# Padding in memory behind each block of 128 runs instead of behind each run

### What does this kernel compute?

```python
# x is 8192 x 256, adj is 8192 x 8192, W is 256 x 256, all float32
h = maximum(layernorm(x), 0)
adj_hat = adj + eye(8192)
d = 1 / sqrt(adj_hat.sum(axis=1))
out = x + ((d[:, None] * adj_hat * d[None, :]) @ h) @ W.T + b
```

### What was edited?

The host no longer puts 64 floats (256 bytes) behind each run, but 8,192 floats (32 KB) behind each block of 128 runs, in `adj_rows` and `adj_cols` alike. A block of either array takes 1,081,344 bytes in memory as before. The runs of a block follow one another without a gap. `x_rows` is laid out without padding before and after.

```diff
-PAD = 64
+PAD = 8192
...
             def cols_of(pair):
-                return adj_cols[pair][:, 0:2 * OWN].rearrange("p (a n) -> p a n", a=2)
+                return adj_cols[pair, 0:P * 2 * OWN].rearrange("(p a n) -> p a n", p=P, a=2)
+
+            def rows_of(tile, i):
+                return adj_rows[tile, i, 0:P * CHUNK].rearrange("(p n) -> p n", p=P)
...
-                sp.dma_start(chunk_of(n), adj_rows[tile, first // CHUNK, :, first % CHUNK:first % CHUNK + width]
+                sp.dma_start(chunk_of(n), rows_of(tile, first // CHUNK)[:, first % CHUNK:first % CHUNK + width]
                              ).then_inc(landed(n)[0], 16)
...
-        rows = np.pad(rows, ((0, 0), (0, 0), (0, 0), (0, PAD)))
-        cols = np.pad(cols.reshape(TILES // 2, P, 2 * OWN), ((0, 0), (0, 0), (0, PAD)))
+        rows = np.pad(rows.reshape(FT, N // CHUNK, P * CHUNK), ((0, 0), (0, 0), (0, PAD)))
+        cols = np.pad(cols.reshape(TILES // 2, P * 2 * OWN), ((0, 0), (0, PAD)))
```

### Where does the old version spend its time?

One profiled execution on the slowest core, in us unless ns is written; L12 is line 12 of the kernel. 1 busy time (PEld: TensorE's weight loads), 2 busy tenths in 40 slices (PEclk: granted clock), 3 DMA queues, 4 the chain that ended last, 5 costly groups with the idle time before them and its releaser, 6 DMA issues.

```text
span 845.9 us, 2989 instructions; the slowest of 8 cores (835.6 to 845.9 us)
## 1 busy us (share of the span) xinstructions
PE 357.1 (42%) x618; PEld 154.7 (18%) x618; DVE 336.6 (40%) x477; ACT 258.8 (31%) x296; POOL 320.9 (38%) x403
## 2 busy tenths in 40 slices
PE   0352252243234422424334354335252425698646
PEld 0111021111011110111111111112121202243434
DVE  3234244234244343444334334334443444443545
ACT  1323223222232232233223333333333234433432
POOL 6453553542634374475642244134323422120000
PEclk9866666666765756757867775767667676799978
DMA  9999999999999999999999999999999999999993
GB/s 278 335 338 338 338 337 337 336 336 340 336 340 339 339 325 341 337 335 336 340 337 337 341 336 335 338 342 336 334 339 336 336 335 330 337 334 338 325 317 116
DMA packets 39332, 278.34 MB, mean 329 GB/s; under 512 B 4369, under 2 KB 4754, under 8 KB 5778
## 3 DMA queue, kind: packets, MB, share of 16 engines
q1 hardware_dynamic: 39314, 278.15, 97.8%
HBM read 277.09 MB, written 1.05 MB: 329 GB/s over the span
## 4 chain that ended last, share of the span: by engine, by line
DMA 86%; ACT 5%; issue 4%; DVE 2%; POOL 2%; PE 1%; SPq 0%; DVEq 0%; POOLq 0%
DMA chunk<-adj_rows 86%; ACT chunk L348 5%; DVE parts L413 1%; PE banks L534 1%; POOL lane_sums L312 1%; POOL lane_sums L311 1%; PE banks L521 0%; DVE x_own L465 0%; POOL h_own L296 0%; POOL root L336 0%; SPq L239 0%; DVE newton_row L419 0%; POOL rstd L270 0%; DVE stats L400 0%; DVE scale L434 0%
## 5 line engine op out<-in xcount | busy, mean ns | idle before, releaser
L475 PE MATMUL banks<-t_tiles,dh 128*128 128x512 f32 x416 | 295.5, 876 | 456.1 <-ACT dh L380 456.1
L413 DVE TENSOR_REDUCE parts<-chunk 128x1 f32<-128x2048 f32 (+1 forms) x114 | 256.4, 2249 | 270.4 <-DMA chunk<-adj_rows 270.4
L348 ACT ACTIVATE chunk<-chunk 128x2048 f32<-128x2048 f32 (+1 forms) x113 | 213.7, 1891 | 446.0 <-DMA chunk<-adj_rows 446.0
L475 PEld LDWEIGHTS banks<-t_tiles,dh 128*128 128x128 f32 x416 | 114.9, 290 | 635.0 <-issue 635.0
L336 POOL TENSOR_TENSOR root<-total,minus_half 128x1 f32<-128x1 f32 x56 | 31.0, 554 | 326.0 <-DVE total L458 325.7
L458 DVE TENSOR_REDUCE total<-parts 128x1 f32<-128x5 f32 (+1 forms) x56 | 8.9, 158 | 151.8 <-ACT chunk L348 151.7
L311 POOL TENSOR_TENSOR lane_sums<-lane_sums,t_tiles 128x1024 f32<-128x1024 f32 x28 | 65.6, 2342 | 8.3 <-DMA t_tiles<-adj_cols 7.8
L312 POOL TENSOR_TENSOR lane_sums<-lane_sums,t_tiles 128x1024 f32<-128x1024 f32 x28 | 65.7, 2345 | 2.2
L296 POOL TENSOR_SCALAR x_ring<-x_ring,meanvar 128x256 f32<-128x256 f32 x56 | 63.7, 1146 | 2.9
L291 POOL TENSOR_SCALAR var_eps<-meanvar 128x2 f32<-128x2 f32 x32 | 7.3, 228 | 150.7 <-DVE meanvar L404 150.5
L380 ACT ACTIVATE dh<-x_ring,scale 128x256 f32<-128x256 f32 x52 | 26.4, 508 | 119.8 <-DVE scale L434 119.8
(11 more groups left out here) (47 smaller groups left out, 109.1 us busy)
## 6 DMA issues: line engine op xcount, KB each, us to landing
chunk<-adj_rows SPq DMA_DIRECT2D x222, 1024.0 KB, 19.6
t_tiles<-adj_cols SPq DMA_DIRECT2D x28, 1024.0 KB, 20.3
x_ring<-x_rows SPq DMA_DIRECT2D x7, 1024.0 KB, 23.0
t_own<-adj_cols SPq DMA_DIRECT2D x4, 1024.0 KB, 22.4
chunk<-adj_rows SPq DMA_DIRECT2D x3, 512.0 KB, 13.5
x_own<-x_rows SPq DMA_DIRECT2D x1, 1024.0 KB, 26.1
out_rows<-x_own SPq DMA_DIRECT2D x3, 256.0 KB, 3.4
chunk<-adj_rows SPq DMA_DIRECT2D x1, 320.0 KB, 13.9
```

Source lines behind the costliest of these rows:

```text
L348: nc.scalar.activation(rows, rows, ACT.Copy, accum_out=parts[:, tile, i:i + 1]).then_inc(act_summed, 1)
L413: nc.vector.tensor_reduce(parts[:, tile, i:i + 1], chunk_of(n), AX, ALU.add).then_inc(dve_summed, 1)
L475: last = nc.tensor.matmul(m_ps[:, IH * f + k, :], features[:, P * f:P * f + P], t_of(tile)[:, BANK * k:BANK * k + BANK], start=start, stop ...
```

### How fast was the old version?

| what | before |
|---|---|
| time, median of 3 runs | 848.31 us |
| the profiled execution's own time | 848.01 us |
| its span on the slowest core (core 3) | 845.9 us |
| spans of the 8 cores | 835.6 to 845.9 us |
| read from memory by core 3, mean rate | 277.09 MB, 329 GB/s with the writes |
| busy: TensorE, VectorE, ScalarE, GpSimd | 42%, 40%, 31%, 38% |

### Did it help?

The edit hardly moved the run time (+0.16%).

Over 20 runs of each, the changed kernel took 849.54 us (848.09 to 850.96) and the kernel before 848.29 us (847.16 to 850.8): a ratio of 1.0016, 95% interval 1.001 to 1.0022. The time is the same within 0.3%; the interval puts the change at 0.10 to 0.22% slower, about 1.4 us.

The account below looks back on a forecast made before the run. The prediction took the input stream as the bound: 277.09 MB at about 338 GB/s is 820 us, with 26 us of slow first slices and tail. To the 848.3 us before it added 8 us: 856 us, range 826 to 884.

Parts of the forecast that it names:

- What bounds the kernel: Whole span: the input stream's rate sets the time, DMA being 86% of the chain; 1% of rate is about 8 us.
- Nothing but addresses changes: Chunk loads: no bytes, transfers or waits added or removed, packets unchanged; run k begins at 8,192k instead of 8,448k bytes.
- The cost of back-to-back runs: Chunk loads: engines starting at equal distances meet in memory more often, 1% of rate, 8 us; slower had chance 0.40.
- The way to the other side: Chunk loads: runs not straddling 8 KB boundaries read more efficiently, about 346 GB/s, 829 us; faster by over 0.3%, chance 0.32.

### Why was the prediction wrong?

**What bounds the kernel: right.** The prediction said that the time follows the rate of the input stream and nothing else. The chain is DMA for 86% before and after, the DMA engines are busy for nine tenths or more of every slice but the last in both, and one core alone, whose stream ran at 422 instead of about 340 GB/s, took 682.4 us instead of 834.44.

**Nothing but addresses changes: right.** It said that packets, bytes and waits stay. There are 39,332 packets of 278.34 MB before and after, with the same counts by size, and the chain that ended last has the same shares.

**The cost of back-to-back runs: wrong in size, and the step that failed.** The prediction put 1% of rate, 8 us, on engines that begin at equal, power-of-two distances and meet in memory more often. Measured, the whole change came to 0.16% of the time (0.10 to 0.22%), about 1.4 us: some six times less. Its sign came out as forecast, but no run shows that engines meet in memory, so the sign is luck as far as is known. No row carried that 1%. The rows at hand were the x loads, whose runs always stood back to back: they landed in 23.0 us, which fits the 20.3 us of an `adj_cols` load plus one queued megabyte of 3.1 us. A loss of 1% on one such megabyte would be 0.03 us, too little to see there. The prediction ruled out a gross loss with these rows, and then put a small loss into its sum for which it had no number. A change within 0.3%, which is what came, got its lowest chance, 0.28.

**The way to the other side: did not occur.** Runs that begin on 8 KB boundaries were to be read at 346 GB/s. The plateau was 335 to 337 GB/s over the eight cores after the change, 336 to 339 before.

**The main cause of the outcome.** With neighbours reading, the stream stands at a shared ceiling of about 340 GB/s, which the layout moves by tenths of a per cent at most. Three other layouts of the same bytes on eight cores (padding behind each run, none at all, `adj_rows` runs 32 KB apart) took 835.84, 837.97 and 835.25 us in one set of runs, all within 0.35%. That the ceiling is shared, and not the core's own, is shown by one core alone: 422 GB/s and 682.4 us. With cores 0 to 3 reading and the other four silent it stayed at 340 GB/s, so neighbours within those four make it. Whether it is the memory itself that they share or a path to it, no run shows. That the ceiling was not merely hiding a cost of the layout is shown by one core alone: 682.4 us (681.31 to 683.57) with padding behind each block and 680.31 us (680.12 to 684.79) with padding behind each run, 421 to 422 GB/s in both, and 314.9 and 315.0 ns for the mean packet of 8 KB.

The Trainium skill, "HBM Reference", section "Specifications (TRN2)", says that the two cores of a memory domain share its bandwidth, and that a core streaming alone gets about 425 GB/s. The one-core run agrees, with 422 GB/s; beside neighbours the cores here got 335 to 342 GB/s, under the page's share of about 358. That the pair is the unit of sharing is the page's statement: sharing was seen here with four and with eight cores and not with one, and no run had exactly two. The traces hold a sign of it, though no proof. When the bytes that each core moves in a quarter of a microsecond are set against their running mean over 20 us, the two cores of a pair (0 and 1, 2 and 3, and so on) slow down together more than other cores do: within 1 us of each other, their correlation is 0.10 to 0.12 in the trace of the kernel before, against at most 0.06 for any other two, and 0.12 to 0.17 against at most 0.09 with cores 0 to 3 alone. With the changed kernel on eight cores it is less clean, 0.09 to 0.20 against at most 0.11.

The Trainium skill, "DMA: Bandwidth & Descriptors", section "Latency and other measured facts", tells of copies between tensors in memory that slow down with rows at large power-of-two distances: 207 GB/s at 512 KiB, 164 at 2 MiB, 103 at 4 MiB. No run here has such distances; with runs 8 KB and 32 KB apart the loads here ran at the same 341 GB/s.

**What stays open.** The last 0.2%. Both kernels whose `adj_rows` runs stand back to back were slower than the kernel before (1.0016, and 1.0021 with no padding), and the one with those runs 32 KB apart was not (0.9995, 0.9985 to 1.0005). This would fit a small cost of neighbouring runs, but no run isolates its mechanism. It may also be somewhat larger than the time of the slowest core tells: in the two profiled executions the slowest core's span rose from 845.9 to 847.7 us, but the mean span of the eight cores from 840.6 to 845.2 us, 0.5%, because before the change cores 2 and 3 alone were that slow. That is one execution of each, so it is not shown; with no padding at all the mean span rose by 0.14% (832.0 to 833.2 us over 23 and 12 runs), no more than the time did.

### What carries over to other kernels?

Where the DMA engines are busy throughout and each core's rate is well under what one core gets alone, the ceiling is shared: fewer bytes, or bytes moved off the shared path, should be worth time (not tried here), and with megabyte loads of 8 KB runs, 8 to 32 KB apart, the layout was worth tenths of a per cent here. Run the kernel on one core before tuning layouts: it tells whether the stream is limited by the core or by its neighbours. When a load in the old trace already has the new layout, compare its landing time at equal queue depth: that bounds the term from above. What is left below that bound, with no row to price it, goes into the range and not into the middle of the forecast.

### What did the runs show of the hardware that was not expected?

- A packet of 8 KB takes 309 ns in the median beside neighbours and 312 ns alone; sharing shows as a tail, not as a slower pace. Alone 99.3% are under 330 ns, beside neighbours about 70%, and 16% take 500 ns or more.
- Runs of 8 KB that stand 32 KB apart are read as fast as runs packed in megabyte blocks: 341 GB/s in both, 835.25 us against 837.97 us packed without padding and 835.84 us with padding behind each run.
- The same kernel took 848.29 us beside the changed one and 835.84 us in the runs of the experiments, 1.5% less, nine times the effect of the change. The rates of the other layouts in those runs were higher to match, 340 to 342 GB/s against 335 to 339. Only kernels run side by side can be compared to tenths of a per cent; what made the two sets differ was not tested.
